# Neighbour count of the first aggregation: mask tiles added in halves on GpSimd, half as many count matmuls

## The diff under test

GpSimd adds the second half of each mask tile (columns 1,024 to 2,047) to the first half, in place, in bf16; a sum is 0, 1 or 2. TensorE counts over the first half alone, with 8 matmuls of 128 columns instead of 16. The count waits for the fold instead of the mask. GpSimd folds tiles 0 to 4 ahead of its routing loop, and tile t + 5 at the head of the loop's turn t, ahead of the pick of rows t; the loop's rolled part is shortened, and its last turns are written out. A semaphore of the second expert layer, `table_done`, is dropped, and its one signal and one wait go to `pos_done`.

```diff
@@ block.gpsimd
+            def fold_mask(t, half):
+
+                pool.wait_ge(s["mask_ready"], t + 1)
+                pool.sem_inc(s["pool_passed"], 1)
+                pool.tensor_tensor(mask[:, half, 0:N // 2], mask[:, half, 0:N // 2], mask[:, half, N // 2:N], ALU.add).then_inc(s["mask_folded"], 1)
+
+            for t in range(5):
+                fold_mask(t, t % 2)
+
             def route_rows(t, c, i):
+                if within(t + 5, NT):
+                    fold_mask(t + 5, (c + 1) % 2)
                 if within(t, NT):
                     pick(t, c)
                 if within(t - 1, NT):
                     place_rows(t - 1, c - 1)
 
-            sweep(pool, route_rows, 0, 4, NT - 4, NT - 3, 4, own, 8)
+            sweep(pool, route_rows, 0, 4, NT - 8, NT - 3, 4, own, 8)
@@ block.vector, keep_table1
-                dve.wait_ge(s["table_done"], 1)
+                dve.wait_ge(s["pos_done"], 2)
@@ block.tensor
             def count(t, half, reused):
 
-                pe.wait_ge(s["mask_ready"], t + 1)
+                pe.wait_ge(s["mask_folded"], t + 1)
                 if reused:
                     pe.wait_ge(s["nrm_ready"], t - 1)
-                for j in range(NT):
-                    last = pe.matmul(bank[half][:, 0:P], ones_b[:, :], mask[:, half, j * P:(j + 1) * P], start=(j == 0), stop=(j == NT - 1))
+                for j in range(NT // 2):
+                    last = pe.matmul(bank[half][:, 0:P], ones_b[:, :], mask[:, half, j * P:(j + 1) * P], start=(j == 0), stop=(j == NT // 2 - 1))
                 last.then_inc(s["count_done"], 1)
@@ block.tensor, behind the last matmul into the table
-            last.then_inc(s["table_done"], 1)
+            last.then_inc(s["pos_done"], 1)
```

More of the change, by code:

```diff
@@ L271, in build @@
         names = """b2_in b2_cut_ready b2_stored b2_rows_zero b2_rows_in sign_ready idx1_ready ln0_done y_scaled y_stats_done
-            zeros_ready x0_zeroed const_in consts mask_ready count_done nrm_ready head_ready inc_ready prod_done x1_done vector_link pool_link
+            zeros_ready x0_zeroed const_in consts mask_ready mask_folded count_done nrm_ready head_ready inc_ready prod_done x1_done vector_link pool_link
             stats_ready rstd_ready ln_ready tr_done xts_ready proj_done gnn_in lg_ready cnt_ready pos_done tiles_ready onehots_ready
-            table_done tab_ready et_in xT_ready totals0_read ov_link row1_ready max_ready pick_ready rank_done slot_ready counts_done over_ready
+            tab_ready et_in xT_ready totals0_read ov_link row1_ready max_ready pick_ready rank_done slot_ready counts_done over_ready
             shared_hidden_done shared_tanh_done shared_gated shared_down_done shared_added
```

## The program it belongs to

```python
def _L0_gnn_ref(cur, incidence_m):
    mask = incidence_m > 0
    head = jax.lax.stop_gradient(mask.astype(incidence_m.dtype))
    head = head / jnp.maximum(jnp.sqrt(jnp.sum(head * head, axis=-1, keepdims=True)), EPS)
    inc = incidence_m + head
    edge_fea = inc @ cur
    edge_degree = jnp.sum(inc, axis=-1, keepdims=True)
    return edge_fea / edge_degree
...
x = x + _L0_gnn_ref(_layernorm(x, axis=-1), adj)
x = x + _L0_ffn_ref(_layernorm(x, axis=-1)[None], ...)[0]   # 64 experts, 2 for each row
x = x + _L1_gnn_ref(_layernorm(x, axis=-1), adj, adj, ...)
x = x + _L1_ffn_ref(_layernorm(x, axis=-1)[None], ...)[0]   # 8 experts, 2 for each row
```

## Where the time went without the edit

| | |
|---|---|
| time, median of 3 | 752.21 us (751.77 to 752.83) |
| the profiled execution | 750.54 us, its span 748.7 us |
| busy share of the span | PE 87%, PEld 76%, DVE 66%, ACT 43%, POOL 34% |
| PE in the stretch 100 to 120 us | 20.00 us of 20.00 busy, granted clock 1.00 |
| POOL, DVE in the same stretch | 17.41 us, 16.45 us |
| the first aggregation | about the first 165 us of the span |

### One profiled run, no edit

The page is one execution under the profiler, slowest core; times in us unless marked ns, Lnnn a source line. Parts: engine busy times, 40 slices in busy tenths (PEclk is TensorE's granted clock), DMA queues, the critical chain, the costliest instruction groups (busy, mean ns, idle before and its releaser), DMA issues.

```text
span 748.7 us, 14519 instructions
## 1 busy us (share of the span) xinstructions
PE 650.5 (87%) x3939; PEld 566.6 (76%) x3940; DVE 496.6 (66%) x1341; ACT 321.5 (43%) x675; POOL 255.5 (34%) x349
## 2 busy tenths in 40 slices
PE   1899999999999999799999999999999209999830
PEld 0788888888999998688888888888888208677620
DVE  5788888866555555784897777677672664655547
ACT  5565556322333333386234434343342208666620
POOL 2006888853666567000000000000000016777740
PEclk9999999999999999899999999999999559999985
DMA  9997447013999995812612211311300302332328
GB/s 339 309 280 202 169 162 268 29 44 90 299 318 306 299 301 169 293 49 82 255 57 84 107 64 67 122 63 63 102 31 15 127 10 76 94 97 90 95 76 301
DMA packets 55638, 112.42 MB, mean 150 GB/s; under 512 B 8807, under 2 KB 35707, under 8 KB 51242
## 3 DMA queue, kind: packets, MB, share of 16 engines
q1 hardware_dynamic: 42986, 87.87, 35.9%
q0 software_dynamic: 8352, 17.73, 7.3%
q10 hardware_dynamic: 4256, 6.29, 2.4%
HBM read 88.74 MB, written 26.14 MB: 153 GB/s over the span
## 4 chain that ended last, share of the span: by engine, by line
PE 66%; DVE 11%; issue 8%; POOL 6%; DMA 5%; SPq 1%; ACT 1%; DVEq 0%; ACTq 0%; POOLq 0%
PE bank L1609 15%; PE bank L1366 15%; PE bank L1511 8%; PE bank L1380 8%; PE bank L1530 4%; DMA adj_buf<-xn_dram,idx_t 2%; PE bank L1580 2%; PE bank L1582 2%; PE banks L1445 2%; PE bank L1505 2%; POOL adj_buf L540 2%; DVE inc_buf L838 2%; PE bank L1445 1%; PE bank L1653 1%; POOL pick_k L463 1%
## 5 line engine op out<-in xcount | busy, mean ns | idle before, releaser
L1609 PE MATMUL bank<-rowsQ,adj_buf 128*128 128x258 f32 x512 | 114.8, 382 | 0.0
L1366 PE MATMUL bank<-rowsP,inc_buf 128*128 128x257 f32 x512 | 113.8, 380 | 0.0
L1380 PE MATMUL bank<-rowsP,inc_buf 128*128 128x257 f32 x480 | 110.6, 382 | 0.0
L556 POOL COPY idx_t<-tab 128x1 int32<-128x1 int32 x8 | 1.6, 194 | 314.9 <-DVEq L1227 314.8
L1366 PEld LDWEIGHTS bank<-rowsP,inc_buf 128*128 128x128 f32 x512 | 97.0, 190 | 14.1
L1609 PEld LDWEIGHTS bank<-rowsQ,adj_buf 128*128 128x128 f32 x512 | 95.9, 189 | 13.8
L1380 PEld LDWEIGHTS bank<-rowsP,inc_buf 128*128 128x128 f32 x480 | 88.8, 190 | 11.4
L505 POOL DMA_INDIRECT pairs_dram<-slbc,idx_t x64 | 60.5, 945 | 43.5 <-DVE slbc L1015 29.6
L730 ACT ACTIVATE negs<-negs 128x2048 f32<-128x2048 f32 x16 | 30.6, 1911 | 66.1 <-DVE negs L1233 66.1
L661 ACT ACTIVATE xT_t<-bank 128x192 f32<-128x192 f32 (+1 forms) x103 | 35.6, 347 | 48.6 <-PE bank L1505 39.6
L548 POOL DMA_INDIRECT pairs_dram<-adj_buf,pair_t x39 | 40.6, 1041 | 19.8 <-issue 9.2
(11 more groups left out here) (252 smaller groups left out, 1337.9 us busy)
## 6 DMA issues: line engine op xcount, KB each, us to landing
adj_buf<-in_adjb SPq DMA_DIRECT2D x24, 1024.0 KB, 5.2
wm<-in_moe SPq DMA_DIRECT2D x32, 384.0 KB, 3.9
w_sb<-in_moe SPq DMA_DIRECT2D x32, 384.0 KB, 5.1
w_sb<-in_adjb SPq DMA_DIRECT2D x8, 1024.0 KB, 6.8
x_dram<-rowsQ SPq DMA_DIRECT2D x8, 771.0 KB, 12.7
xio<-x_dram SPq DMA_DIRECT2D x64, 96.4 KB, 4.0
inc_buf<-pairs_dram SPq DMA_DIRECT2D x16, 256.0 KB, 5.0
w_sb<-in_w ACTq DMA_DIRECT2D x2, 2048.0 KB, 13.4
```

The source lines that it names most:

```text
L1366: last = pe.matmul(dst[:, 0:cols], lhs[:, half, j * P:(j + 1) * P], rhs[:, j, 0:cols], start=(j == 0), stop=(j == NT - 1))
L1380: last = pe.matmul(bank[2 + half][:, 0:D + 1], inc_buf[:, half, j * P:(j + 1) * P], rowsP[:, j, 0:D + 1], start=(j == 0), stop=(j == NT - 1))
L1609: last = pe.matmul(bank[2 + half][:, 0:DA], adj_buf[:, half, j * P:(j + 1) * P], rowsQ[:, j, 0:DA], start=(j == 0), stop=(j == NT - 1))
```

## A guess before measuring

The prediction took TensorE and GpSimd both to be at their limit, GpSimd's turn setting TensorE's. Late steps +13.5 us, early steps -2.2 us, start about +1.7 us: sum +13 us, 765 us, range 755 to 777.

## On the chip

The edit cost 3.1% of the run time.

The changed kernel takes 775.76 us (median of 4 runs, 774.23 to 777.06), against 752.23 us before: a ratio of 1.0312, with a 95% interval of 1.029 to 1.0333. It is 23.5 us slower. The profiled execution took 776.24 us, its span is 774.4 us.

What follows compares the result with a forecast made beforehand.

Steps and rivals of the forecast that it cites:

- That the first aggregation is not bound by TensorE's work alone: Steady steps of the first aggregation: GpSimd's sum of the picks, ending every 8.72 us, already sets TensorE's turn.
- That the early steps would give back 2.2 us: Early steps, where GpSimd still has room: the halved count saves 0.55 us in each of 4, 2.2 us.
- The fold's length: GpSimd's added operation of 1,024 columns a step: estimated at 0.9 to 1.8 us, say 1.5 us.
- 9 late steps at 1.5 us: Some 9 steps bound by GpSimd's turn: each lengthens by the fold's 1.5 us, 13.5 us more, turn about 10.2 us.
- The start at +1.7 us: Start of the kernel: the third mask tile's fold falls beside VectorE's two long operations and costs about 1.7 us.
- The rival, that the fold would hide in time in which GpSimd stands still anyway: Fold runs beside VectorE, TensorE keeps its turn, most of 8.8 us is won: about 746 us; faster given 0.09.

## Review

### Why the prediction had the direction right and the sizes wrong

**Main cause.** The kernel became 23.5 us slower since GpSimd's fold of 2.1 us and VectorE's operations stand still beside each other, in the part of the step that sets the pace. With the same folds written to a tile that nobody reads, and the full count of 16 blocks that does not wait for them, the kernel took 778.9 us; with the halved count and no folds it took 753.2 us, as the kernel before (753.6 us beside it). The loss is the fold's own time on GpSimd and VectorE, and neither the count nor its longer chain.

The prediction was 765 us, range 755 to 777, and 775.8 us lies at the upper end of that range. Its sum of 13 us was too low in each of its three terms: 13.5 us for the late steps against 18.4, 2.2 us given back early against 0.4, and 1.7 us at the start against 5.7.

**That the first aggregation is not bound by TensorE's work alone: right.** The prediction held that GpSimd's turn already sets TensorE's, although TensorE's busy time reads 20.00 of 20 us there. The kernel with half the count and no fold shows it: its turn stays at 8.72 us, and TensorE waits 0.35 us for the pick in each. What the prediction did not see is that the turn is a ring: the rank matmul (which waits for GpSimd's pick), eight product blocks, VectorE's pair (its two passes over 2,048 columns that build a product's left side), the end of the pick behind the pair, and the next rank matmul, 3.87 + 4.62 + 0.23 = 8.72 us. The count runs beside VectorE's pair and is not in the ring. With VectorE's second pass taken away the turn of the changed kernel fell from 10.81 to 8.97 us.

**That the early steps would give back 2.2 us: wrong.** They gave 0.4 us in the one profiled execution, which is not clear of the spread from one execution to the next (with the halved count alone, the reciprocal of product 3 came 1.6 us later than before, not earlier), and with the halved count alone the whole kernel gained nothing (ratio 0.9998, 0.9986 to 1.0011). The step that failed is taking removed busy time for won time in steps where no row had shown that TensorE was last.

**The fold's length: wrong by 0.6 us.** The prediction put it at 1.5 us, between once and twice a fill's time per column. It takes 2.12 us when nothing else is in its way, and a fold of 64 columns takes 0.32 us, so 960 columns more take 1.80 us, 1.9 ns a column, against 0.9 ns a column for the fill. The Trainium skill, "GPSIMD Engine Reference", sections "Instruction dispatch" and "Specifications", gives about 2.5 cycles per element as the floor of a GpSimd operation with two inputs, and 1.2 GHz; 1,024 x 2.5 / 1.2 GHz would be 2.13 us, an estimate. The trace agrees for the whole operation (2.12 us); its 1.9 ns a column is a little under the 2.1 ns of that figure.

**9 late steps at 1.5 us: right in kind, low in size.** The late turn, from the end of one pick to the next in the steady steps, grew by 2.1 us (8.72 to 10.81), and ten turns cost 18.4 us instead of 13.5. In the turn taken apart (10.98 us, 2.26 more than before), 0.9 us is VectorE's first pass, which stands still until the fold has ended (3.19 us instead of 2.29), and 1.36 us is the rest of the pick, which no longer fits ahead of the pair and comes behind it. Of the seven late turns the fold holds the pair's first pass in two, by 0.9 to 1.0 us, and a short VectorE operation ahead of the pair in three, by 2.4 to 2.7 us. The prediction named the rest of the pick and not the hold on VectorE: it had read that GpSimd stands still beside VectorE, and not that VectorE stands still beside GpSimd. In "SBUF — State Buffer", section "SBUF: two separate sides", the Trainium skill says that GpSimd shares a pair of ports, as an exclusive lock, with those VectorE operations that have two inputs in this memory or run in a two-port mode, that whichever starts first has it for its whole instruction, and that the other blocks. The rows of the pair agree in both directions: pick operations of 0.3 to 0.5 us take 2.1 to 2.5 us beside the pair, and the pair's pass waits for a fold that began first. The shorter VectorE operations do not show that order: those held ahead of the pair began, by their rows, 0.5 to 0.8 us before the fold. That it is a port no run here shows.

**The start at +1.7 us: wrong, it is 5.7 us.** The prediction saw a cost only where the third tile's fold falls beside VectorE's pair. It missed that folds hold VectorE: the normalising of the rows takes 7.05 us instead of 5.25, and the third tile's pair 4.25 and 4.09 us instead of 2.29 each. With the first five tiles left unfolded the kernel took 770.6 us, 5.2 us less, and the reciprocal of the first product, which starts as that pair ends, was back at its old place (38.66 us, 38.97 before).

**The rival, that the fold would hide in time in which GpSimd stands still anyway: wrong for this fold, right for a short one.** With a fold of 64 columns the turn stayed at 8.72 us and the kernel at 753.3 us. GpSimd has 3.9 us between the pick's end and VectorE's pair, nearly full already; 0.3 us still fitted, 2.1 us did not.

**The place of the fold.** With the fold behind the pick instead of ahead of it, the kernel took 785.5 us, 9.7 us more than the change as made, as the count then waited 34.4 us for folds instead of 16.4. So the place ahead of the pick is not by itself what costs; no third place was tried.

**What stays open.** TensorE's clock fell to its lower level for parts of two late stretches and of one at the start of the changed kernel (a granted mean of 0.91 from 100 to 120 and from 140 to 160 us, 0.85 from 30 to 40 us, each behind waits). In the turns that begin at 112.64 and 145.03 us 16 product matmuls took 5.1 and 5.4 us instead of 3.7, which put VectorE's pair off to 5.2 and 5.6 us behind the rank matmul, instead of 3.9; but the picks then fitted beside it, and the turns were 10.6 and 10.5 us, no longer than the others. Long turns come without it too: from 120 to 140 us the granted mean was 1.00, and the turn there was 10.8 us; with the same folds written to a tile that nobody reads the granted mean was 1.00 from 100 to 140 us, and the turns were 10.8 to 11.0 us. How much of the 23.5 us goes to the clock was not separated.

### What to carry to other kernels

Before moving work to an engine, follow one turn of the steady pipeline round until it closes, and count the moved work where it stands in that ring: half of a count that had kept TensorE busy for 17.7 us lay outside the ring and was worth nothing, 2.1 us a step inside it cost 18.4 us in ten turns. Count an operation moved to GpSimd against VectorE as well: here 2.1 us of GpSimd's adding held VectorE's work up, and VectorE's passes held GpSimd's. An engine that reads 100% busy may still be paced by another: look whether, in every turn, one of its operations starts a few hundredths of a microsecond behind the end of what it waits for.

### What the runs showed of the hardware that was not expected

- A GpSimd operation on two columns, begun 0.08 us behind the start of one of VectorE's passes, takes 2.25 us instead of 0.2 (L460 at 108.84 us). Between two passes only 0.03 us apart, GpSimd ends the operation that was held: so in the kernel before a pair of passes covers two operations of 0.3 to 0.5 us. Of the shortest ones a second gets through: at 108.7 us a held copy and one of 0.18 us both end before the next is caught.
- The hold also meets VectorE operations with one tile as input: the normalising of 256 columns takes 2.53 us instead of 0.41 when a fold begins 0.24 us behind its start (103.61 us, in the kernel without VectorE's second pass). An indirect DMA issue of GpSimd was still running when it began; which of the two held it first is not shown. Two columns are enough: in the changed kernel VectorE's operation that computes the slots of the rows (L904, 128x2) took 2.81 us instead of 0.16.
- The fill of 2,048 columns on GpSimd took 0.9 ns a column, the addition of two bf16 inputs 1.9 ns a column.
